# Two expert layers of 42 slots: the slot loops written out, the slot registers filled ahead of the first slot

### What does this kernel compute?

```python
x = x + gnn0(layernorm(x), adj)
# layer 0: h = relu(x @ w1[e] + b1[e]); y_e = h @ w2[e] + b2[e]; top-2 softmax mix; layernorm
x = x + ffn0(layernorm(x))
x = x + gnn1(layernorm(x), adj, adj)      # top-350 of tanh(adj * adj) per row, then a graph product
# layer 1: h = silu(x @ w1[e]) * (x @ w2[e]); y_e = h @ w3[e]; top-2 softmax mix
x = x + ffn1(layernorm(x))                # hidden width 256 in both
```

### What does the change do?

`run_slots` no longer has a loop: it calls the step of every slot with plain numbers, on all five engines. SyncE, TensorE and ScalarE load all 42 of their table entries with two loads of 21 before the first slot (ScalarE starts the first two weight transfers between its two loads). GpSimd no longer copies a slot's destination column (`early`) into `dest` with an add; its indirect DMA reads the column of `early` itself. The path for slots beyond 42 still uses `dest`.

```diff
-        def run_slots(engine, step, depth, fetch=None):
-            held = [None]
-            def one(s, lo, hi, i, h):
-                step(s, lo, hi, i, h % RING, held[0] and held[0][h % UNROLL:])
-            def peeled(s):
-                if fetch is not None and s % UNROLL == 0:
-                    held[0] = fetch(s)
-                one(s, s, s, s // RING, s % UNROLL)
-            for s in range(LOOP_FROM):
-                peeled(s)
-            with engine.Fori(LOOP_FROM // UNROLL, LOOP_TO // UNROLL) as i:
-                if fetch is not None:
-                    held[0] = fetch(i * UNROLL)
-                for h in range(UNROLL):
-                    one(i * UNROLL + h, LOOP_FROM + h, LOOP_TO - UNROLL + h, i * (UNROLL // RING) + h // RING, h)
-            for s in range(LOOP_TO, MAIN + depth):
-                peeled(s)
+        def all_slots(table, kind, largest):
+            half = MAIN // 2
+            return window(table, kind, 0, 0, half, largest) + window(table, kind, half, 0, MAIN - half, largest)
+        def run_slots(step, depth, held=None):
+            for s in range(MAIN + depth):
+                step(s, s, s, s // RING, s % RING, held)
...
-                def settle(s, lo, i, h):
-                    pool.wait_ge(early_ready[l], s + 1)
-                    if lo >= RING:
-                        pool.wait_ge(row_out[l][h], 16 * i)
-                    G.tensor_tensor(dest[:, h:h + 1], early[:, bass.ds(s, 1)], fill_rows[:, 0:1].bitcast(i32),
-                                    ALU.add).then_inc(dest_ready[l], 1)
                 def step(s, lo, hi, i, h, _):
                     if live(lo, hi, 0):
-                        pool.wait_ge(dest_ready[l], s + 1)
+                        pool.wait_ge(early_ready[l], s + 1)
                         pool.wait_ge(out_ready[l], s + 1)
-                    if live(lo, hi, -1):
-                        settle(s + 1, lo + 1, *rounds(i, h, -1))
-                    if live(lo, hi, 0):
                         G.indirect_dma_start(
-                            out=expert_out, out_offset=bass.IndirectOffsetOnAxis(ap=dest[:, h:h + 1], axis=0),
+                            out=expert_out, out_offset=bass.IndirectOffsetOnAxis(ap=early[:, s:s + 1], axis=0),
                             in_=slot_out[:, h, :], in_offset=None, bounds_check=last_row,
                             oob_is_err=False).then_inc(row_out[l][h], 16)
...
-                run_slots(sp, step, 0, lambda s: window(slot_row, ENG.SP, s, 0, UNROLL, E * RUN - P))
+                run_slots(step, 0, all_slots(slot_row, ENG.SP, E * RUN - P))
...
-                run_slots(pe, step, DOWN, lambda s: window(slot_expert, ENG.PE, s, -DOWN, UNROLL - DOWN, E - 1))
+                run_slots(step, DOWN, all_slots(slot_expert, ENG.PE, E - 1))
```

More of the change, by code:

```diff
@@ L77, in gnn_moe_gnn_moe_kernel @@
     UP, DOWN = 2, 4
-    UNROLL = 2 * RING
-    LOOP_FROM = -(-(DOWN + RING) // UNROLL) * UNROLL
-    LOOP_TO = MAIN // UNROLL * UNROLL
     FILTER_FROM, FILTER_TO = DOWN, MAIN - 1
@@ L160, in gnn_moe_gnn_moe_kernel @@
         early = sb("early", [P, SLOTS], i32)
-        dest = sb("dest", [P, RING], i32)
+        dest = sb("dest", [P, 1], i32)
         nat = region[:, 0:RING * N].rearrange("p (r n) -> p r n", r=RING)
@@ L269, in gnn_moe_gnn_moe_kernel @@
         early_ready = pair("early_ready")
-        dest_ready = pair("dest_ready")
         up_done = pair("up_done")
@@ L414, in step @@
                         sp.dma_start(slot_in[:, h, :],
-                                     dispatched[bass.ds(rows[0], P), :]).then_inc(row_in[l][h], 16)
+                                     dispatched[bass.ds(rows[s], P), :]).then_inc(row_in[l][h], 16)
                 sp.wait_ge(slots_known[l], 1)
@@ L558, in return_rows @@
                 more.append(is_beyond(pool))
-                settle(0, 0, 0, 0)
-                run_slots(pool, step, 0)
+                run_slots(step, 0)
                 with pool.If(more[-1] > 0):
@@ L707, in first_up_weights @@
             def first_up_weights(l):
-                first = window(slot_expert, ENG.Activation, 0, 0, UP, E - 1)
+                half = MAIN // 2
+                held = window(slot_expert, ENG.Activation, 0, 0, half, E - 1)
                 for s in range(UP):
-                    up_weights(l, 0, s, first[s])
+                    up_weights(l, 0, s, held[s])
+                return held + window(slot_expert, ENG.Activation, half, 0, MAIN - half, E - 1)
             def row_to_send(s, lo, i, h):
@@ L726, in step0 @@
                         last = nc.scalar.activation(hidT[:, b, f * P:(f + 1) * P], bank[2 + b][:, f * P:(f + 1) * P],
-                                                    ACT.Relu, bias=b1T[:, f, bass.ds(experts[0], 1)])
+                                                    ACT.Relu, bias=b1T[:, f, bass.ds(experts[s - UP], 1)])
                     last.then_inc(hidT_ready[0], 1)
                 if live(lo, hi, -UP):
-                    up_weights(0, *rounds(i, h, -UP), experts[RING])
+                    up_weights(0, *rounds(i, h, -UP), experts[s + UP])
                 if lo >= FILTER_FROM and hi < FILTER_TO:
@@ L737, in _ @@
             more.append(is_beyond(act))
-            first_up_weights(0)
-            run_slots(act, step0, DOWN, lambda s: window(slot_expert, ENG.Activation, s, -UP, UNROLL + UP, E - 1))
+            held = first_up_weights(0)
+            run_slots(step0, DOWN, held)
             def one_more0(s, k):
@@ L784, in step1 @@
                 if live(lo, hi, -UP):
-                    up_weights(1, *rounds(i, h, -UP), experts[0])
+                    up_weights(1, *rounds(i, h, -UP), experts[s + UP])
             act.wait_ge(slots_known[1], 1)
@@ L789, in _ @@
             more.append(is_beyond(act))
-            first_up_weights(1)
-            run_slots(act, step1, DOWN, lambda s: window(slot_expert, ENG.Activation, s, UP, UNROLL + UP, E - 1))
+            held = first_up_weights(1)
+            run_slots(step1, DOWN, held)
             def one_more1(s, k):
@@ L1088, in _ @@
             more.append(is_beyond(dve))
-            run_slots(dve, step0, DOWN)
+            run_slots(step0, DOWN)
             beyond_main(dve, more, one_more0)
@@ L1172, in _ @@
             more.append(is_beyond(dve))
-            run_slots(dve, step1, UP)
+            run_slots(step1, UP)
             beyond_main(dve, more, one_more1)
@@ L1310, in step @@
                             last = T.matmul(bank[6 + b][:, 0:D], hidT[:, b, f * P:(f + 1) * P],
-                                            w_down[:, bass.ds(experts[0], 1), f, :],
+                                            w_down[:, bass.ds(experts[s - DOWN], 1), f, :],
                                             start=(f == 0), stop=(f == FH - 1))
```

### Where does the old version spend its time?

One profiled execution on the slowest core, in us unless ns is written; L12 is line 12 of the kernel. 1 busy time (PEld: TensorE's weight loads), 2 busy tenths in 40 slices (PEclk: granted clock), 3 DMA queues, 4 the chain that ended last, 5 costly groups with the idle time before them and its releaser, 6 DMA issues. The chain is left out here.

```text
span 474.5 us, 7879 instructions
## 1 busy us (share of the span) xinstructions
PE 326.1 (69%) x1751; PEld 235.9 (50%) x1752; DVE 285.9 (60%) x1028; ACT 187.6 (40%) x397; POOL 203.7 (43%) x313
## 2 busy tenths in 40 slices
PE   3666999999654887776720499999840088888910
PEld 2544555565343676565620245444440088888910
DVE  1999785247778467767778880007778134444507
ACT  3779374154321056767762412212420123333400
POOL 2022020100777846777852430000577536766830
PEclk9989899999955578989975589999955579999965
DMA  8697440320114444555405046000173656766635
GB/s 290 262 370 272 167 178 0 111 68 1 46 51 118 102 126 134 155 145 143 121 17 176 0 161 194 0 1 0 38 223 107 168 154 214 228 223 221 202 94 188
DMA packets 50591, 64.91 MB, mean 137 GB/s; under 512 B 7332, under 2 KB 38481, under 8 KB 48512
## 3 DMA queue, kind: packets, MB, share of 16 engines
q1 hardware_dynamic: 33728, 39.57, 26.9%
q10 hardware_dynamic: 12096, 16.52, 10.6%
q0 software_dynamic: 4736, 8.47, 5.7%
HBM read 41.89 MB, written 12.94 MB: 116 GB/s over the span
## 5 line engine op out<-in xcount | busy, mean ns | idle before, releaser
L1187 PE MATMUL bank<-adjT,xagg 128*128 128x512 f32 x256 | 122.5, 607 | 2.3 <-DVE xagg L843 2.0
L505 POOL DMA_INDIRECT dispatched<-xmoe,pos x64 | 63.8, 997 | 101.9 <-DVE pos L932 83.6
L532 POOL DMA_INDIRECT expert_out<-slot_out,dest x84 | 85.6, 1019 | 19.2 <-issue 9.9
L1187 PEld LDWEIGHTS bank<-adjT,xagg 128*128 128x128 f32 x256 | 45.5, 194 | 39.7 <-issue 39.3
L1200 PE MATMUL bank<-ident,region 128*128 128x128 f32 x256 | 39.9, 303 | 20.3 <-DVE adjT L860 9.9
L1200 PEld LDWEIGHTS bank<-ident,region 128*128 128x128 f32 x256 | 34.1, 157 | 38.0 <-issue 28.2
L1321 PE MATMUL bank<-slotT,adjT 128*128 128x128 f32 x336 | 46.1, 282 | 0.0
L1310 PE MATMUL bank<-region,hbuf 128*128 x168 | 30.8, 309 | 18.5 <-ACT hbuf L726 14.6
L1321 PEld LDWEIGHTS bank<-slotT,adjT 128*128 128x128 f32 x336 | 42.6, 199 | 0.0
L1329 PE MATMUL bank<-ident,slot_in 128*128 128x128 f32 x84 | 24.4, 293 | 25.8 <-DMA slot_in<-dispatched 22.8
L1159 DVE TENSOR_TENSOR hbuf<-adjT,bank 128x256 f32<-128x256 f32 x42 | 17.7, 421 | 38.9 <-ACT adjT L783 36.9
(11 more groups left out here) (167 smaller groups left out, 484.8 us busy)
## 6 DMA issues: line engine op xcount, KB each, us to landing
region<-in_adj_dram SPq DMA_DIRECT2D x16, 1024.0 KB, 6.4
adjT<-region ACTq DMA_DIRECT2D x42, 256.0 KB
slot_in<-dispatched SPq DMA_DIRECT2D x84, 65.0 KB
region<-in_L_ffn_w_dram ACTq DMA_DIRECT2D x42, 128.0 KB, 2.1
region<-in_L_ffn_w_dram SPq DMA_DIRECT2D x2, 2048.0 KB, 11.1
dispatched<-fill_rows SPq DMA_DIRECT2D x32, 65.0 KB, 3.5
region<-expert_out SPq DMA_DIRECT2D x4, 512.0 KB, 5.6
adjT<-expert_out SPq DMA_DIRECT2D x4, 512.0 KB, 5.6
```

The lines of the kernel that those rows point to most:

```text
L505: G.indirect_dma_start(out=dispatched, out_offset=bass.IndirectOffsetOnAxis(ap=pos[:, k, t:t + 1], axis=0), in_=xmoe[:, t, :], in_offset=N ...
L532: G.indirect_dma_start(out=expert_out, out_offset=bass.IndirectOffsetOnAxis(ap=dest[:, h:h + 1], axis=0), in_=slot_out[:, h, :], in_offset ...
L1187: return [lambda j=j: T.matmul(bank[g][:], xagg[:, j, :], adjT[:, j, g * GW:(g + 1) * GW], start=(j == first), stop=(j == last)) for j in ...
```

### How fast was the old version?

| | |
|---|---|
| median of 3 runs | 475.17 us (475.16 to 477.37) |
| span of the profiled execution | 474.5 us, 7879 instructions |
| PE (TensorE) busy | 326.1 us, 69% |
| DVE (VectorE) busy | 285.9 us, 60% |
| POOL (GpSimd) busy | 203.7 us, 43% |
| ACT (ScalarE) busy | 187.6 us, 40% |
| first to last slot transpose, layer 0 | 167.27 to 234.00 us |
| first to last slot transpose, layer 1 | 380.62 to 448.54 us |

### What happened to the run time?

Run time went down by 3.6%.

The changed kernel takes 459.12 us (median of 4 runs, 457.36 to 461.57) against 476.24 us for the kernel before (4 runs): ratio 0.9643, 95% interval 0.9599 to 0.9687. The profiled execution spans 455.6 us against 474.5.

A forecast was written before the change was run, and what follows sets the result against it. The prediction took the edge every eight slots, passed by all five engines, to hold the kernel back: 475.2 - 13 (layer 0) - 8 (layer 1) + 4 (loads ahead of slot 0) = 458 us, range 449 to 467.

The forecast's parts named there:

- the price: Ahead of slot 0 in both layers: loading 42 registers was to cost 2 us a layer, 4 us in all.
- the largest term: Layer 0: removing five loop edges was to give back about 2.6 us each, 13 us.
- The edge itself costs this, not only the table load: Layer 1, loop entry: ScalarE and GpSimd lose 2.81 and 2.39 us, though GpSimd loads no registers there.
- Layer 0, forecast 13 us from five edges: Layer 0: entry, three turns and exit removed, about 2.6 us each, all on the path, 13 us.
- The forecast's own two paces: Layer 0: a slot costs 1.80 us on average before; without GpSimd's add, ScalarE and VectorE set some 1.33 us.
- Layer 1, forecast 8 us: Layer 1: 2.1 us for each of four edges, 8 us, part being caught up later; TensorE paces at 1.44 us.
- The loads ahead of the first slots, forecast 4 us: Ahead of slot 0: about 1 us a load; one more, larger loads put at 2 us a layer, 4 us.
- The way to the slower side: Both layers: written-out code stalls for fetching as often as the loop turned, plus 4 us, about 480 us; slower 0.04.

### Why was the prediction right, and where its reasons were not?

Forecast were 458 us, in a range of 449 to 467, and a faster kernel; measured were 459.1. The total was right, but partly by luck: the gain of layer 0 was put at three quarters of what was measured, the price at half of it, and these errors have opposite signs. The mechanism given for the largest term was in the main wrong.

The main cause of the 17 us: in layer 0 two limits lay one behind the other, and the change took both away. One was the load of table entries into registers on ScalarE every eighth slot, 2.4 to 2.7 us in which ScalarE, and for want of it TensorE and VectorE, did nothing. The other was GpSimd, which with an add and an indirect DMA per slot needs at least 1.38 us a slot, more than the 1.29 us that a slot of layer 0 takes in the changed kernel. Without the add GpSimd needs 1.28, so that it, VectorE and ScalarE are now all at their limit there. With the loops written out but the tables still read every eight slots, the kernel took 471.9 us (0.9903 of before) with the add and 474.4 (0.9965) without it, so taking the add away gained nothing. With all values loaded ahead but the add kept it took 473.7 (0.9942), so loading ahead gained nothing on balance: against the kernel before it shortened the two slot stages by 3.3 and 6.6 us and lengthened the waits ahead of them by 5.9 and 5.6. With both it took 459.1 (0.9643). Layer 0 alone, from first transpose to last row return, tells the same: 75.9, 76.0 and 74.2 us, and 60.0 with both. No run took the add away with the loop left in place.

- **"The edge itself costs this, not only the table load" was wrong in the main** (the edge is the place after every eighth slot, where the loop turned and the tables were read). It was read from GpSimd standing idle for 2.39 us at the loop's entry though it loads no registers. But the row on GpSimd began at 395.32, right behind ScalarE's copy of 394.91 to 395.18, which it has to wait for: it was ScalarE's load handed on, under the name "issue". With no loop and the same loads, ScalarE stood idle for 2.1 to 2.4 us at the same places in layer 0; with the loop kept and one value loaded in place of eight in layer 1, that layer shrank from 75.0 to 68.3 us and the kernel to 0.9862 of its time. Writing the loops out by itself gave 0.9903, about 4 us, with the add in place; without the add the kernel stood at 0.9965.
- **Layer 0, forecast 13 us from five edges, gave 17.4.** All 13 were booked to the edges, as five times the wait of about 2.6 us. That left out what a wait costs behind it: in the kernel with no loop and the same loads TensorE waited 2.31 us and then had a granted clock of 0.67 over 5 us, and eight slots took 3.6 us more than in the changed kernel. The forecast's own two paces, 1.80 us a slot before and 1.33 after, would have made 20 us of 42 slots. The pace that the forecast named without the add, 1.33 us a slot, was about right (1.29). What was missed is that with the add kept the same edges gave 3.3 us in place of 17.4: at 1.54 us a slot GpSimd falls behind, and VectorE waits for the ring of buffers (8.2 us of it in 51). An add put in a path that nothing else holds up costs more than its 0.2 us, since it can also stand behind an operation of VectorE (0.65 us). Even without its wait for a landing it cost layer 0 10.6 us.
- **Layer 1, forecast 8 us, gave 8.9.** TensorE's own 1.44 us a slot was read rightly as the floor there, and it still is (1.45). Most of this gain does not need the add taken away: with the add kept, the loops written out and the values loaded ahead the stage was already 6.6 us shorter than before.
- **The loads ahead of the first slots, forecast 4 us, cost 8.0 in the profiles** (2.5 and 5.5 us). This term was mis-sized because it counted loads, about 1 us each, and not values: SyncE's 34 more values and one more load cost 5.45 us, TensorE's 6.0 us (9.08 of issue time, read with the add put back, against 3.04 before), at most 0.16 and 0.18 us for each value. The Trainium skill, DMA: Bandwidth & Descriptors, section Latency and other measured facts, gives a floor of about 0.6 us for a `tensor_load`. Taken for one of these loads, as an estimate, it would make 1.2 us for the one load more in each of the two layers, far too small; no run here shows the floor. The 8.0 is itself on the low side: TensorE's clock ahead of layer 0 was 0.74 in the profile after and 0.50 in the one before, and in the run with the add put back, which had 0.50 too, the waits ahead of the first slots grew by 5.9 and 5.6 us.
- **The way to the slower side**, written-out code that stalls for its own fetching as often as the loop turned, did not come true: no slot of TensorE in layer 0 waited more than 0.57 us in mid-stage.

In sum, the gains were put 5.3 us too low (21 for 26.3) and the price 4.0 us too low (4 for 8.0), so that the total came out within 2 us by luck.

### What carries over to other kernels?

Where an engine reads a table of parameters into registers inside a pipeline, count the values and not the loads, and put the read where something else is being waited for: here SyncE's 42 values lengthened the wait behind the last scatter of layer 1 by 5.5 us, and by nothing when they were read ahead of it, though the kernel's time did not fall by a clear amount (457.4 against 459.1 us). When one limit is taken away, look up what the next engine in line needs for each step with nothing in its way (start to start, in a stretch where it is behind): here either half of the change alone would have been dropped as worthless. Idle time marked "issue" just behind another engine's row is to be checked against what the instruction waits for before a cause is built on it.

### What did the runs show of the hardware that was not expected?

- Loading table entries into registers costs at most 0.16 us a value on SyncE and 0.18 on TensorE (34 more values and one more load took 5.45 and 6.04 us longer). With 42 values, SyncE started its first load of rows 7.9 us behind the last scatter of layer 1, and TensorE showed 9.1 us of issue time ahead of layer 0.
- A pause of 2.3 us of TensorE is paid twice: behind it, in the run without a loop and with the tables read by eight, the granted clock was 0.67 over 5 us, between its two levels of 0.50 and 1.00, and four down matmuls took 1.20 us in place of 0.71.
- A GpSimd add over one column took 0.18 to 0.25 us in most slots, and up to 0.79 in layer 0 of the run with the add put back and 0.65 in the one without its wait. In these two runs every add of more than 0.3 us (15 and 12 of 42) ended 0.03 to 0.05 us behind a squaring operation of VectorE, which has two inputs.
- GpSimd sends indirect DMAs of 128 rows back to back no faster than one in 1.27 to 1.28 us in layer 0 of the changed kernel: 0.97 us busy and 0.30 us between two.
- TensorE's clock in the bias matmuls ahead of layer 0 differs between executions: granted 0.50 from 151 to 165 us in the profile before and in both with the values loaded ahead and the add kept, 0.74 on average in the one after. With 0.50 throughout TensorE ends its bias work some 5 us later, and its long load of 42 values then comes to stand on the path: with the add put back the first transpose of layer 0 came at 173.2 us in place of 168.9. That fits the two pairs of times of the changed kernel (457.4 and 457.7, 460.5 and 461.6 us), but there is no profile of the second pair, so this is inferred.
